# Mixer of a two-block hybrid network: order of masks, low parts, gates and the state's sum, and expert loads two steps on

### Which function is being tuned?

```python
proj = xn @ in_proj_w.T
z, xc, B, C, dt = split(proj)                       # 3072, 3072, 128, 128, 48
xc = silu(causal_conv4(xc))                         # with a conv state
dt = softplus(dt + dt_bias); A = -exp(A_log)
h = exp(A * dt_t) * h + B_t x_t                     # for each token, 48 heads, state 128 x 64
y_t = h C_t + D * x_t
out = (rms(y) * silu(z)) @ out_proj_w.T
x = x + out
```

### What was edited?

In step 1 GpSimd makes the low part WZL ahead of the mask of step 3, where the mask came first. In the last two steps it takes over the gate of step 9 from VectorE (POOL_GATES is now 10), and the mask of step 11 moves from the end of step 9 to step 10, behind that gate and two token products. VectorE's sum H1 moves from the end of chunk 0's step to chunk 1's step, right behind M. The expert weights are loaded two steps later, the last two pairs behind the loop.

```diff
-POOL_GATES = STEPS - 3
+POOL_GATES = STEPS - 2
...
+            def load_experts(q):
+                two = slice(2 * q, 2 * q + 2)
+                sp.dma_start(WU2[:, two, :], wu2[:, two, :]).then_inc(w2_loaded[q // 2], 16)
+                sp.dma_start(WD2[:, two, :], wd2[:, two, :]).then_inc(w2_loaded[q // 2], 16)
+
             for n in range(2, STEPS + 1):
...
-                if n < STEPS:
-                    q = n - 2
-                    two = slice(2 * q, 2 * q + 2)
-                    sp.dma_start(WU2[:, two, :], wu2[:, two, :]).then_inc(w2_loaded[q // 2], 16)
-                    sp.dma_start(WD2[:, two, :], wd2[:, two, :]).then_inc(w2_loaded[q // 2], 16)
+                if 4 <= n < STEPS:
+                    load_experts(n - 4)
...
+            load_experts(8)
+            load_experts(9)
             sp.dma_start(BU6[:, :], bu6).then_inc(last_loaded, 16)
...
                 skip(n)
+                if n == STEPS - 2:
+                    mask(STEPS - 1)
                 if n and n % NT == 0:
                     left_of_state(n // NT)
-                if n + 2 < STEPS - 1:
+                if 1 != n < STEPS - 3:
                     mask(n + 2)
                 if n % NT == NT - 1 and n + 1 < STEPS:
...
-                if n + 2 == STEPS - 1:
+                if n == 1:
                     mask(n + 2)
...
                 dve.tensor_tensor(M[:, c, :, :], E[:, c, :, :], GT[:, c, :].unsqueeze(1).to_broadcast([P, GH, P]),
                                   op=ALU.mult).then_inc(mix_ready, 1)
+                if c:
+                    dve.wait_ge(s_in_psum, g + 1)
+                    dve.wait_ge(h1_begun, g + 1)
+                    dve.tensor_tensor(H1[:, :], PS[5], H1[:, :], op=ALU.add).then_inc(h1_ready, 1)
                 if n > POOL_GATES:
                     gate(n - 1)
...
-                if c == 0:
-                    dve.wait_ge(s_in_psum, g + 1)
-                    dve.wait_ge(h1_begun, g + 1)
-                    dve.tensor_tensor(H1[:, :], PS[5], H1[:, :], op=ALU.add).then_inc(h1_ready, 1)
```

### What did one profiled run look like?

One profiled execution on the slowest core, in us unless ns is written; L12 is line 12 of the kernel. 1 busy time (PEld: TensorE's weight loads), 2 busy tenths in 40 slices (PEclk: granted clock), 3 DMA queues, 4 the chain that ended last, 5 costly groups with the idle time before them and its releaser, 6 DMA issues.

```text
span 327.3 us, 5700 instructions; the slowest of 8 cores (321.7 to 327.3 us)
## 1 busy us (share of the span) xinstructions
PE 303.3 (93%) x1890; PEld 242.5 (74%) x1900; DVE 236.8 (72%) x541; ACT 172.0 (53%) x483; POOL 205.3 (63%) x188
## 2 busy tenths in 40 slices
PE   6899759999899997999999999999999999999995
PEld 2786647888777786767999985469999966575573
DVE  4377983799999998754999976249999845336434
ACT  1397771796768775135798850337777412021220
POOL 3545897799999999246799995438999511000000
PEclk9599985999999998999999999999999999999999
DMA  6948998579857570008300000000000000000000
GB/s 140 314 163 174 226 291 226 179 224 233 219 234 246 176 217 0 0 2 293 126 0 3 0 3 1 0 2 0 2 1 3 2 0 0 2 0 0 2 1 16
DMA packets 11133, 30.46 MB, mean 93 GB/s; under 512 B 2232, under 2 KB 3168, under 8 KB 10720
## 3 DMA queue, kind: packets, MB, share of 16 engines
q1 hardware_dynamic: 11104, 30.10, 32.0%
HBM read 29.91 MB, written 0.18 MB: 92 GB/s over the span
## 4 chain that ended last, share of the span: by engine, by line
PE 46%; DVE 11%; POOL 2%; issue 2%; ACT 1%; POOLq 0%; DVEq 0%; ACTq 0%
PE BANKS L1232 6%; PE BANKS L1420 5%; PE BANKS L1422 5%; PE BANKS L1421 5%; PE BANKS L1441 3%; PE BANKS L1442 2%; PE BANKS L1443 2%; PE BANKS L1576 2%; PE BANKS L1247 2%; PE BANKS L1349 2%; DVE bn L866 1%; PE BANKS L1598 1%; POOL rstd L401 1%; PE BANKS L1593 1%; PE BANKS L1516 1%
## 5 line engine op out<-in xcount | busy, mean ns | idle before, releaser
L513 POOL TENSOR_TENSOR UL<-WU,UH 128x512 fp32r<-128x512 f32 x40 | 51.8, 1296 | 11.6 <-ACT UH L733 8.3
L1420 PE MATMUL BANKS<-XH,UH 128*128 128x256 f32 x160 | 45.3, 283 | 0.0
L1421 PE MATMUL BANKS<-XL,UH 128*128 128x256 f32 x160 | 44.9, 280 | 0.0
L1422 PE MATMUL BANKS<-XH,UL 128*128 128x256 f32 x160 | 44.8, 280 | 0.0
L1232 PE MATMUL BANKS<-zerob 128*128 128x512 bf16 x172 | 43.1, 393 | 1.6 <-DVE zerob L881 1.2
L1232 PEld LDWEIGHTS BANKS<-zerob 128*128 128x128 bf16 x178 | 17.6, 101 | 20.9 <-issue 4.1
L472 POOL TENSOR_TENSOR RBE<-RBE,CMASK 128x1024 f32<-128x1024 f32 x11 | 27.2, 2470 | 6.2 <-DMA RBE<-cum_rows 6.2
L519 POOL TENSOR_TENSOR DL<-WD,DH 128x256 fp32r<-128x256 f32 x40 | 29.9, 749 | 1.4 <-ACT DH L738 1.4
L1420 PEld LDWEIGHTS BANKS<-XH,UH 128*128 128x128 f32 x160 | 30.1, 188 | 0.7 <-DVE XL L1043 0.7
L1422 PEld LDWEIGHTS BANKS<-XH,UL 128*128 128x128 f32 x160 | 30.3, 189 | 0.0
L1070 DVE SCALAR_TENSOR_TENSOR X<-BANKS,CW,X 128x256 f32<-128x256 f32 x68 | 29.5, 475 | 0.9 <-PE BANKS L1445 0.9
(11 more groups left out here) (281 smaller groups left out, 788.2 us busy)
## 6 DMA issues: line engine op xcount, KB each, us to landing
RBE<-cum_rows SPq DMA_DIRECT2D x11, 512.0 KB, 7.2
WU<-in_wu SPq DMA_DIRECT2D x10, 512.0 KB, 8.5
WX<-in_wx SPq DMA_DIRECT2D x6, 512.0 KB, 8.3
WZ<-in_wz SPq DMA_DIRECT2D x6, 512.0 KB, 9.4
WO<-in_wout SPq DMA_DIRECT2D x6, 512.0 KB, 8.9
WD<-in_wd SPq DMA_DIRECT2D x10, 256.0 KB, 8.9
H<-in_h SPq DMA_DIRECT2D x6, 256.0 KB, 7.6
WX<-in_w SPq DMA_DIRECT2D x1, 1024.0 KB, 7.0
```

The lines of the kernel that those rows point to most:

```text
L513: pool.tensor_tensor(UL[:, n % RING, :], WU2[:, n % N2, :], UH[:, n % RING, :].bitcast(FP32), op=ALU.subtract).then_inc(ul_ready, 1)
L1420: pe.matmul(to, high, XH[:, k, :], start=k == 0, stop=False)
L1421: pe.matmul(to, high, XL[:, k, :], start=False, stop=False)
L1422: ins = pe.matmul(to, low, XH[:, k, :], start=False, stop=k == KD - 1)
```

### What were the times without the change?

| | |
|---|---|
| median of 3 runs | 327.71 us (327.68 to 328.87) |
| profiled execution | 329.12 us, span of its slowest core (core 6) 327.3 us |
| spans of the 8 cores | 321.7 to 327.3 us |
| PE, DVE, ACT, POOL busy | 303.3, 236.8, 172.0, 205.3 us |
| mixer, core 6, 70 to 120 us | DVE 49.3, POOL 49.2, PE 46.7 us busy of 50 |
| mixer, core 6, 50 to 60 us | granted TensorE clock 0.68; DVE busy 4.99 us of 10 |

### What did the forecast say?

VectorE and GpSimd were taken as almost always busy from the fourth to ninth mixer step, so only the two ends could change the time: 327.7 - 4 + 4.6 = 328.3 us, between 324.5 and 331.5 us.

### What happened to the run time?

Slower: a run takes 1.5% more time than it did.

The kernel after takes 333.03 us (median of 4 runs, 330.97 to 333.25) against 327.69 us before (326.08 to 328.87): ratio 1.0152, interval 1.0093 to 1.0211. It is slower, by about 5 us. The forecast was 328.3 us. All medians, ratios and intervals here are of fast runs; two of the six runs with the end alone, two of the ten with the loads alone and one of the ten with the low part first alone ran in a slower state and are left out, as are two of the kernel before beside the last two kernels.

A forecast was written before the change was run, and what follows sets the result against it.

The forecast's parts named there:

- the right chain: Last steps: gate and two products ahead of the mask make the z product 4.7 us later; whole end costs 4.6 us.
- The feared case: Last step: TensorE, idle over six us, stays at half clock throughout; end costs about 8 us, kernel takes 331.5 us.
- the 4 us that the first steps were to gain: First steps: slow cores come near core 0, which ends 5.6 us earlier; 4 of the 5.6 us taken as gain.
- leaves their totals alone: Fourth to ninth mixer steps: moving equal work on almost always busy VectorE and GpSimd leaves totals unchanged; only the ends matter.
- the likeliest case: Whole kernel: first steps -4 us, end +4.6 us, giving 328.3 us, no change within half a per cent; chance 0.40.

The follow-up runs named there:

- the end alone: Kernel before with only GpSimd taking step 9's gate and step 11's mask behind that gate and two token products: 331.6 us, ratio 1.0184.
- the last two kernels: Two kernels, each the kernel before with one change: expert loads two steps later (324.55 us, ratio 0.9930); low part ahead of step 1's mask (327.2 us, ratio 1.0000).

### Why was the prediction wrong?

**The main cause: the last two steps, mostly through the z product that stands behind the late mask.** With GpSimd's gate of step 9 and the mask of step 11 behind it as the only change, the kernel took 331.6 us, a ratio of 1.0184 to the kernel before; the whole change has 1.0152. In the changed kernel VectorE idles 8.43 us ahead of step 10's z product on every core, and from step 9's z product to the mixer's last sums it takes 27.2 us on average, where it took 22.05. Of these 5.2 us, 3.9 lie ahead of step 10's z product (10.95 us behind the one before, instead of 7.08). Putting step 10's tanh of z ahead of the eight exponentials, with the mask left late, brought this end to 22.9 us and the kernel to 327.68 us, a ratio of 1.0061. With the end put back as before instead, the end took 23.3 us and the ratio was 1.0068.

**For this part the forecast had the right chain, and its size came near partly by luck.** It named the chain (gate, two products, mask, exponentials, tanh, z product) and counted 4.7 us up to the z product and 4.6 us for the whole end; measured were 3.9 and 5.2. Two errors cancel in part: 0.8 us too much ahead of the product, and behind it 0.1 us less where 1.3 us more were measured. The z product came less late than counted, since VectorE's step 9 is some 0.6 us longer with the sum in it: gate and products took 5.5 us (121.60 to 127.08), but they begin 0.16 us behind step 9's z product, where the old mask began 0.73 us behind it; with the end alone changed, the sum in its old place, the gate began 0.73 us behind it too, and the product came 11.70 us behind the one before instead of 10.95. The mask took 2.33 us instead of 3.35, as forecast. The 1.3 us behind the product fit TensorE's restart at half clock after its stop of 5.56 us: eight matmuls took 3.78 us instead of 1.89, but within the same step it was back (0.63 us a matmul at 137.75, 0.39 at 138.48). The feared case, half clock through the whole last step, did not come.

**The step that failed: the 4 us that the first steps were to gain.** The forecast took the slowest core's stall of 3.51 us ahead of step 2's z projection and its distance of 5.6 us to an undisturbed core, and said that with the low part first and the loads out of the way the slow cores would come near that one. There was no gain: with the end put back and these changes kept, the kernel was not 4 us faster than before but slower, by a ratio of 1.0068 (1.0040 to 1.0095). The cores came near each other instead: from the first mask to step 9's z product the eight cores took 90.8 to 96.4 us before and 92.7 to 94.1 us after, on average 0.5 us less. The core that was slowest gained 3.5 us, and the two best lost 1.6 and 3.1 us. Three things are in this. The loads and the low part were each run alone; the sum was run only together with the loads:

- The later loads do help: alone they made the stretch 90.5 us and the kernel faster, 324.55 us, ratio 0.9930 (0.9887 to 0.9973). GpSimd's waits for decay rows behind the first mask fell to 0.1 us on an average core, from 2.6 us before (1.5 us with the end alone changed, where the loads are the old ones).
- The low part first does not. Alone it left the time the same (ratio 1.0000, interval 0.9965 to 1.0036); on top of the later loads and the moved sum it made the stretch 1.7 us longer and the kernel 1.2 us slower (328.42 against 327.21 us). GpSimd can't make the low part before ScalarE has the high part, for which it now idles 3.15 us on most cores; the mask had filled that time. TensorE's stop of 3.51 us on the slowest core before became one of 2.50 us on the slowest core after, a few instructions on, ahead of the gate's transposes.
- The sum behind M is not neutral. The forecast had it that moving equal work "leaves their totals alone". With the later loads the ratio to the kernel before was 0.9930 without the moved sum and 1.0015 with it, two intervals that just don't overlap; the stretch grew by 0.9 us and the end by 1.1 us. In the trace M, where it starts during GpSimd's mask, ends 1.08 us after it whichever order is chosen, and the sum, which ran while M would have waited, now runs after it: M's busy time rises from 20.65 to 24.7 us, the total of sum and M with it.

The Trainium skill, page "SBUF — State Buffer", section "SBUF: two separate sides", says that a VectorE instruction with two SBUF inputs and a GpSimd instruction that reads SBUF take a shared pair of ports as an exclusive lock, and that the later of the two waits for the whole instruction of the other. The trace agrees for M and the mask: M took 1.22 us with GpSimd idle and 2.62 us when it began 0.85 us behind a mask of 2.39 us.

**A second fault was the base.** The profiled execution from which the stall and the 5.6 us were read took 329.12 us, 1.4 us over the median, and was not a usual one: its eight cores took 324.2 us on average, where in the 42 later runs of the kernel before they took 320.7 to 323.1 us, 321.7 in the mean. So part of what was to be gained wasn't in the median. In that profile five of eight cores stop 2.8 to 4.3 us ahead of step 2's z projection; with the end alone changed, the same first steps were profiled without such a stop there on any core (three cores stop 2.7 to 3.2 us two steps later), and the first stretch took 92.2 us on average instead of 93.7. An estimate of the usual first stretch of the kernel before is 321.7 less 182.5 us for what follows the mixer, 22.05 for the end and some 25.4 until the first mask (the mean of the eight profiles): about 91.7 us. By it the 93.2 us of the changed kernel are a loss of about 1.5 us and no gain, which fits the ratio of 1.0068. Why the first loads land so differently from core to core stays open.

So the likeliest case should have been between -0.5 us (from the two profiles) and +1.5 us (by the estimate) for the first steps and +5.2 us for the end, 332.4 to 334.4 us on 327.7, instead of -4 and +4.6. Measured were 333.03 us.

### What carries over to other kernels?

Before work is put ahead of a mask or a load on a queue, look for what stands behind it on the next engine that doesn't need it: here one product on VectorE and one tanh on ScalarE, in order behind exponentials that they have nothing to do with, turned 5.5 us of work into 5.2 us of time, and changing that one order took the end from 27.2 back to 22.9 us. A wait that one instruction fills is not free time for another: ask what the instruction put in its place waits for. And read a gain from all cores and from a usual execution, not from the slowest core of one profile: compare the profile's spans with those of the other runs first.

### What did the runs show of the hardware that was not expected?

The same instructions cost VectorE 4.0 us more or less by their order alone (M's twelve, 20.65 against 24.7 us on average), as M, where it starts during a mask, ends about 1.08 us after it. It works the other way round too: in the kernel before, step 11's mask began 0.14 us behind M on core 6 and took 3.35 us, with M at 1.26. TensorE's half clock also fell on some cores of a run and not on others: in the kernel before, the end took 21.5 us on cores 2, 3, 5 and 7, whose granted clock was 1.00 from 121 to 133 us, and 22.4 to 22.7 us on cores 0, 1, 4 and 6, where it was 0.86, with the same program on each and the same stop of 1.83 to 1.86 us on all eight.
